# Softmax sums ahead of the value products, reciprocals spread by six 512-column products

### Which function is being tuned?

```python
# layer 0
q, k, v = heads(x @ Wq), heads(ctx @ Wk), heads(ctx @ Wv)
probs = softmax(q @ k.T / sqrt(16))
x = merge(probs @ v) @ Wo + bo + x
# layer 1
hs = mha(x @ Wq, ctx[:, :60] @ Wk, ctx[:, :60] @ Wv)          # 8 heads
ca = ctx[:, 60:]
q1 = einsum('btc,th->bch', ca, Wq_ca)[:, indices]             # 192 channels
hs1 = mha(q1, x, x)                                           # softmax over all 1024 rows
hs2 = mha(hs1 @ Wq, ca @ Wk_ca, ca @ Wv_ca)
out = (hs + hs2) @ Wout + b_out + x
```

### What does the change do?

In both layers the sums of a half are computed in one go after its exponentials and ahead of its value products. The reciprocals are split in a high part (ScalarE) and a low part (VectorE), each written as four 128x128 blocks that hold one column block's 32 rows and zeros elsewhere. The spread becomes six F32R products of 128 rows and 512 columns (three feature tiles, two parts) in place of twelve float32 products of 32 rows and 128 columns. The multiply goes over feature tiles instead of column blocks, and the cast of a tile waits for that tile. The step lists are reordered to match. E0 and E1 are converted to F32R at the start, and some buffers share memory. The changes to layer 1 not shown are those of layer 0; START and LAST are changed like STEADY.

```diff
-           [("sT", 8), ("sT", 9)], [("pv", 0), ("pv", 1), ("pv", 2)])
+           [("sT", 8), ("sT", 9)], [("sums", 0)], [("pv", 0)], [("pv", 1), ("pv", 2)])
...
 START
-         ("reciprocals0", 0, 0), ("normalize0", 0, 0), ("split_o0", 0, 0), ("output0", 0, 0, 0),
+         ("reciprocals0", 0, 0), ("attend0", 0, 0, 5), ("rec_split0", 0, 0), ("attend0", 0, 0, 6), ("normalize0", 0, 0), ("split_o0", 0, 0), ("output0", 0, 0, 0),
...
 STEADY
-          ("values1", 0, 1), ("reciprocals1", 0, 1), ("channel_maxima", 0, 2), ("shift0", 1, 0), ("normalize1", 0, 1),
+          ("sums1", 0, 1), ("reciprocals1", 0, 1), ("rec_split1", 0, 1), ("values1", 0, 1), ("channel_maxima", 0, 2), ("shift0", 1, 0), ("normalize1", 0, 1),
...
-          ("project1", 1, 0, 2), ("naturals", 1, 0, 0), ("attend0", 1, 1, 4), ("naturals", 1, 0, 1),
-          ("reciprocals0", 1, 1), ("naturals", 1, 0, 2), ("naturals", 1, 0, 3), ("maxima1", 1, 0, 0),
-          ("maxima1", 1, 0, 1), ("maxima1", 1, 0, 2), ("blocks1", 1), ("maxima1", 1, 0, 3), ("normalize0", 1, 1),
-          ("split_o0", 1, 1), ("shift1", 1, 0), ("output0", 1, 1, 0), ("scores1", 1, 0, 0), ("output0", 1, 1, 1),
-          ("scores1", 1, 0, 1), ("scores1", 1, 0, 2), ("scores1", 1, 0, 3), ("values1", 1, 0), ("reciprocals1", 1, 0),
-          ("normalize1", 1, 0), ("split_o1", 1, 0), ("output0", 1, 1, 2), ("split1", 1, 1), ("output1", 1, 0, 0),
+          ("project1", 1, 0, 2), ("naturals", 1, 0, 0), ("attend0", 1, 1, 4), ("blocks1", 1), ("reciprocals0", 1, 1),
+          ("attend0", 1, 1, 5), ("rec_split0", 1, 1), ("attend0", 1, 1, 6), ("normalize0", 1, 1), ("naturals", 1, 0, 1),
+          ("naturals", 1, 0, 2), ("naturals", 1, 0, 3), ("maxima1", 1, 0, 0), ("split_o0", 1, 1), ("maxima1", 1, 0, 1),
+          ("maxima1", 1, 0, 2), ("maxima1", 1, 0, 3), ("output0", 1, 1, 0), ("shift1", 1, 0), ("scores1", 1, 0, 0),
+          ("output0", 1, 1, 1),
+          ("scores1", 1, 0, 1), ("scores1", 1, 0, 2), ("scores1", 1, 0, 3), ("sums1", 1, 0), ("reciprocals1", 1, 0),
+          ("rec_split1", 1, 0), ("values1", 1, 0), ("normalize1", 1, 0), ("split_o1", 1, 0), ("output0", 1, 1, 2), ("split1", 1, 1), ("output1", 1, 0, 0),
...
+        recH, recL = sb("recH", [P, QT, P], F32R), sb("recL", [P, QT, P], F32R)
...
+        def wait_spread(eng, b, layer, s):
+            if s:
+                (R0, R1)[layer].wait_full(eng, b, "rec", 0, 2)
+            elif layer:
+                R0.wait_full(eng, b, "rec", 1, 2)
+            elif not (isinstance(b, int) and b == 0):
+                R1.wait_full(eng, b - 1, "rec", 1, 2)
...
 ScalarE
+            def rec_split(b, layer, s, rec):
...
+                wait_spread(act, b, layer, s)
+                for c in range(QT):
+                    nc.scalar.activation(recH[:, c], rec[:], ACT.Copy, scale=group_rows[:, c:c + 1]).then_inc(rec_hi, 1)
...
             def split_o0(b, s):
-                act.wait_ge(sums0_read, (b * 2 + s) * 2 + 2 + 1)
-                for t in range(3):
+                for t in range(3):
+                    R0.wait_read(act, b, "rec", s, t)
                     nc.scalar.copy(q0H[:, t], o0[:, t]).then_inc(o0_hi, 1)
...
 VectorE
+            def rec_split(b, layer, s, rec):
...
+                wait_spread(dve, b, layer, s)
+                for c in range(QT):
+                    dve.wait_ge(rec_hi, spreads(b, layer, s) * QT + (c + 1))
+                    nc.vector.scalar_tensor_tensor(recL[:, c], rec[:], group_rows[:, c:c + 1], recH[:, c].bitcast(F32),
+                                                   ALU.mult, ALU.subtract).then_inc(rec_lo, 1)
...
             def normalize0(b, s):
-                for c in range(QT):
-                    o = o0[:, :, P * c:P * c + P]
...
-                    ins = nc.vector.tensor_tensor(o, o, rec.rearrange("p (t c) -> p t c", t=3), ALU.mult)
...
+                for t in range(3):
+                    R0.wait_read(dve, b, "pv", s, t)
+                    R0.wait_full(dve, b, "rec", s, t)
+                    R0.read(nc.vector.tensor_tensor(o0[:, t], o0[:, t], R0.bank("rec", s, t)[:], ALU.mult), "rec", s, t)
...
 TensorE
-                    for p in pairs_of(t):
+                def sums():
+                    pe.wait_ge(sums0_read, u + 1)
+                    for p in range(PAIRS0):
+                        R0.wait_read(pe, b, "sT", s, p)
                         for c in range(QT):
                             last = nc.tensor.matmul(sums0[32 * c:32 * c + 32, 0:P], OH0[:, p],
                                                     P0[:, p, P * c:P * c + P], start=(p == 0),
...
+            def spread_reciprocals(ring, b, layer, s, E):
+                n = spreads(b, layer, s) * QT + QT
+                pe.wait_ge(rec_hi, n)
+                for t in range(3):
+                    e = E[:, P * t:P * t + P]
+                    products(ring, b, ("rec", s, t), P, [(e, rec[:].rearrange("p c q -> p (c q)")) for rec in (recH, recL)],
+                             lo=None if t else (1, rec_lo, n))
+
             def normalize0(b, s):
-                for c in range(QT):
...
-                    for t in range(3):
-                        last = nc.tensor.matmul(dst[:, P * t:P * t + P], E0[32 * c:32 * c + 32, P * t:P * t + P],
-                                                rec0[32 * c:32 * c + 32], start=True, stop=True)
...
+                spread_reciprocals(R0, b, 0, s, E0)
```

More of the change, by code:

```diff
@@ L138, in ring0_order @@
         yield ("maxT", s)
-        yield from ((what, s, i) for part in ATTEND0 for what, i in part)
+        yield from ((what, s, i) for part in ATTEND0 for what, i in part if what != "sums")
         yield from (("rec", s, t) for t in range(3))
@@ L214 @@
           ("channel_maxima", 0, 11), ("split0", 1, 1), ("attend0", 1, 0, 4), ("channel_shift", 0),
-          ("reciprocals0", 1, 0), ("normalize0", 1, 0), ("channel_values", 0, 0), ("split_o0", 1, 0), ("channel_values", 0, 1), ("channel_values", 0, 2), ("output0", 1, 0, 0),
+          ("reciprocals0", 1, 0), ("attend0", 1, 0, 5), ("rec_split0", 1, 0), ("attend0", 1, 0, 6), ("normalize0", 1, 0),
+          ("channel_values", 0, 0), ("split_o0", 1, 0), ("channel_values", 0, 1), ("channel_values", 0, 2), ("output0", 1, 0, 0),
           ("output0", 1, 0, 1), ("channel_values", 0, 3), ("channel_values", 0, 4),
@@ L236 @@
         ("scores1", 1, 1), ("channel_maxima", 3), ("scores1", 1, 2), ("channel_maxima", 4), ("scores1", 1, 3),
-        ("channel_maxima", 5), ("values1", 1), ("channel_maxima", 6), ("reciprocals1", 1), ("channel_maxima", 7),
-        ("normalize1", 1), ("channel_maxima", 8), ("split_o1", 1), ("channel_maxima", 9), ("channel_maxima", 10),
+        ("channel_maxima", 5), ("sums1", 1), ("reciprocals1", 1), ("rec_split1", 1), ("values1", 1), ("channel_maxima", 6),
+        ("channel_maxima", 7), ("normalize1", 1), ("channel_maxima", 8), ("split_o1", 1), ("channel_maxima", 9), ("channel_maxima", 10),
         ("output1", 1, 0), ("channel_maxima", 11), ("output1", 1, 1), ("channel_shift",), ("output1", 1, 2),
@@ L254 @@
 LOADS_OF = LOADS[0:6], LOADS[6:8], LOADS[8:]
-CONSTS = ("bo0", "bo1", "ident", "OH0", "OH1", "E0", "E1", "mKB0", "mKB1", "mCAS")
+CONSTS = ("bo0", "bo1", "ident", "OH0", "OH1", "mKB0", "mKB1", "mCAS")
 CONTEXT = ("ctxD", "Wk0", "Wk1", "Wkca", "Wvca", "m8", "Wq1T", "Wv0", "Wv1", "mV0", "mV1", "tok")
@@ L294, in layers @@
         ones1 = loaded("ones1_sb", "ones1", [P, PAIRS1, P])
+        E0, E1 = loaded("E0_sb", "E0", [P, 3 * P]), loaded("E1_sb", "E1", [P, 3 * P])
         const = {k: sb(f"{k}_sb", list(a[k].shape)) for k in CONSTS}
-        bo0, bo1, ident, OH0, OH1, E0, E1, mKB0, mKB1, mCAS = (const[k] for k in CONSTS)
+        bo0, bo1, ident, OH0, OH1, mKB0, mKB1, mCAS = (const[k] for k in CONSTS)
         X = sb("X_sb", [P, 3, S])
+        with ExitStack() as inner:
+            raw_tok = inner.enter_context(nc.sbuf_tensor("raw_tok", list(a["tok"].shape), F32))
         GS = sb("GS_sb", [97, S], F32R)
@@ L300, in layers @@
         nmaxT1 = sb("nmaxT1", [P, HALF], F32R)
-        KT0, KTS = sb("KT0", [P, 3, NK]), sb("KTS", [96, PAIRS0, NK])
+        with ExitStack() as inner:
+            KTS = inner.enter_context(nc.sbuf_tensor("KTS", [96, PAIRS0, NK], F32))
+        hs = sb("hs", [CH, 2, H1, D1])
+        KT0 = sb("KT0", [P, 3, NK])
         mKS = sb("mKS", [96, 2])
@@ L313, in layers @@
         nmax0 = sb("nmax0", [P, QT, H0])
-        rec0 = sb("rec0", [P, P])
+        rec0, group_rows = sb("rec0", [P, P]), sb("group_rows", [P, QT])
+        recH, recL = sb("recH", [P, QT, P], F32R), sb("recL", [P, QT, P], F32R)
         with ExitStack() as inner:
@@ L319, in early @@
                 return inner.enter_context(nc.sbuf_tensor(f"early_{name}", shape, dt))
-            raw = {k: early(k, list(a[k].shape)) for k in CONTEXT}
+            raw = {k: early(k, list(a[k].shape)) for k in CONTEXT if k != "tok"} | {"tok": raw_tok}
```

(118 more changed lines are left out.)

2 lines of the change are left out of this document (removed), and 7 rows, old and new, of the table START.

### What did one profiled run look like?

One profiled execution on the slowest core, in us unless ns is written; L12 is line 12 of the kernel. 1 busy time (PEld: TensorE's weight loads), 2 busy tenths in 40 slices (PEclk: granted clock), 3 DMA queues, 4 the chain that ended last, 5 costly groups with the idle time before them and its releaser, 6 DMA issues.

```text
span 755.2 us, 11005 instructions
## 1 busy us (share of the span) xinstructions
PE 653.7 (87%) x3958; PEld 444.0 (59%) x3958; DVE 342.6 (45%) x605; ACT 274.4 (36%) x520; POOL 92.1 (12%) x78
## 2 busy tenths in 40 slices
PE   2996777899989988998999988998999988998895
PEld 1763654675656656675656656665656656664563
DVE  5552460555462444255462444255463454255603
ACT  1223234332334535242334535242333535242161
POOL 5321300022010003022010003022010003000000
PEclk8778897899898989999988979999988979999797
DMA  8945141014100333014100333014100332000002
GB/s 256 225 119 200 51 132 45 1 38 126 41 2 2 94 100 95 1 40 132 34 2 1 93 98 97 1 40 129 38 2 0 89 90 68 1 11 0 1 1 70
DMA packets 35278, 48.43 MB, mean 64 GB/s; under 512 B 13139, under 2 KB 17667, under 8 KB 35232
## 3 DMA queue, kind: packets, MB, share of 16 engines
q1 hardware_dynamic: 33984, 43.03, 21.2%
q0 software_dynamic: 1248, 4.72, 2.0%
HBM read 17.85 MB, written 9.60 MB: 36 GB/s over the span
## 4 chain that ended last, share of the span: by engine, by line
PE 67%; DVE 14%; issue 5%; ACT 5%; DMA 5%; SPq 4%; DVEq 0%; ACTq 0%
PE bank L1121 46%; PE bank L1347 7%; PE bank L1194 3%; DVE cmax L1003 3%; SPq L478 3%; PE bank L1199 3%; DVE nmax L894 2%; DMA loaded_EX<-in_EX 2%; DMA loaded_Wq<-in_Wq 1%; DVE PO L979 1%; PE bank L1222 1%; PE bank L1299 1%; PE bank L1312 1%; ACT q1H L742 1%; PE bank L1251 1%
## 5 line engine op out<-in xcount | busy, mean ns | idle before, releaser
L758 ACT ACTIVATE PO<-bank 128x384 f32<-128x384 f32 x128 | 54.3, 498 | 46.0 <-PE bank L1121 45.7
L684 ACT ACTIVATE loaded_P<-bank 128x512 f32<-128x512 f32 x80 | 43.1, 598 | 60.7 <-PE bank L1121 60.5
L1003 DVE TENSOR_REDUCE cmax<-bank 128x1 f32<-128x512 f32 x96 | 59.5, 675 | 9.0 <-PE bank L1121 8.8
L1347 PE MATMUL bank<-PO,X1N_sb 128*64 128x192 f32 x512 | 57.5, 362 | 0.0
L894 DVE TENSOR_REDUCE nmax<-bank 128x8 f32<-128x512 f32 x64 | 40.6, 683 | 28.6 <-PE bank L1121 28.5
L613 POOL TENSOR_TENSOR XL<-X_sb,XH 128x1024 fp32r<-128x1024 f32 x8 | 18.8, 2348 | 277.9 <-ACT XH L657 277.9
L1121 PE MATMUL bank<-QS,KS_sb 116*128 116x512 f32 x80 | 34.8, 513 | 15.3 <-ACT loaded_P L684 6.5
L1121 PE MATMUL bank<-GS_sb,CAS_sb 96*128 96x512 f32 x96 | 42.1, 493 | 5.3 <-DVE cmax L1003 3.8
L1347 PEld LDWEIGHTS bank<-PO,X1N_sb 128*64 128x64 f32 x512 | 35.2, 148 | 17.0 <-issue 10.6
L940 DVE SCALAR_TENSOR_TENSOR X_sb<-bank,bo_sb,X_sb 128x512 f32<-128x512 f32 x24 | 18.0, 750 | 53.8 <-PE bank L1121 53.8
L1121 PE MATMUL bank<-PO,V_sb 128*128 128x512 f32 x80 | 37.2, 606 | 4.1 <-ACT PO L729 2.6
(11 more groups left out here) (166 smaller groups left out, 1283.0 us busy)
## 6 DMA issues: line engine op xcount, KB each, us to landing
QS<-q0H SPq DMA_DIRECT2D x176, 64.0 KB, 2.0
X_sb<-in_xT POOLq DMA_DIRECT2D x6, 768.0 KB, 6.2
QS<-q0L SPq DMA_DIRECT2D x64, 64.0 KB, 2.0
out_T<-x1T SPq DMA_DIRECT2D x8, 512.0 KB, 2.9
X_sb<-in_xT SPq DMA_DIRECT2D x2, 768.0 KB, 10.0
QS<-nmaxT SPq DMA_DIRECT2D x8, 160.0 KB
scratch_V<-early_V SPq DMA_DIRECT2D x1, 1280.0 KB, 7.4
V_sb<-scratch_V SPq DMA_DIRECT2D x4, 320.0 KB, 3.3
```

The lines of the kernel that those rows point to most:

```text
L684: R0.read(nc.scalar.activation(P0[:, i], R0.bank("sT", s, i)[:], ACT.Exp, scale=SCALE0), "sT", s, i)
L758: R1.read(nc.scalar.activation(PCA[:, n % CSLOTS], R1.bank("csT", p, kt)[:, 0:PC], ACT.Exp, scale=SCALE1), "csT", p, kt)
L1003: R1.read(nc.vector.tensor_reduce(cmax2[:, m, s:s + 1], R1.bank("cmax", m, s)[:], axis=AX.X, op=ALU.max), "cmax", m, s)
L1347: last = nc.tensor.matmul(sums1[64 * i:64 * i + 64, 0:C], X1N[:, kt, head:head + 64], PCA[:, n % CSLOTS, C * i:C * i + C], start=(kt == 0) ...
```

### How long did it take before?

| what | us |
|---|---|
| time, median of 3 runs | 753.44 (750.0 to 758.77) |
| profiled execution, its own time | 757.07 |
| its span | 755.2 |
| TensorE (PE) busy | 653.7 (87%) |
| PE weight loads (PEld) | 444.0 (59%) |
| VectorE (DVE) busy | 342.6 (45%) |
| ScalarE (ACT) busy | 274.4 (36%) |
| GpSimd (POOL) busy | 92.1 (12%) |
| mean granted TensorE clock | 0.898 |

### Faster or slower?

New time over old: 0.9587, so faster.

| | before | after |
|---|---|---|
| time, median | 751.97 us (4 runs) | 722.87 us (4 runs, 720.71 to 724.77) |
| ratio, 95% interval | | 0.9587, 0.9545 to 0.9629 |
| profiled execution, its own time / its span | 757.07 / 755.2 us | 722.94 / 721.2 us |
| TensorE busy | 653.7 us | 628.0 us |
| TensorE idle (span less busy) | 101.5 us | 93.2 us |

The account below looks back on a forecast made before the run. The prediction took TensorE, busy for 87% of the span, to bound the kernel. Its terms, 9 + 5 + 5 - 3 = 16 us gained, gave about 737 us, 8 times in 10 between 727 and 748.

Parts of the forecast that it names:

- Sums ahead of the value products: Both layers: value products run while the reciprocal is inverted and split; nearly all 9 us of TensorE's waits gone.
- Shorter spread products: Spread in each of 16 halves: six products last 1.6 us instead of 1.92 us, 0.3 us less each, 5 us gained.
- the eight small operations: Per half, four on ScalarE and four on VectorE, 1 us on each engine, mostly under value products; charged within 3 us.
- Casts by tile: Tail of a half: casts run behind multiplies by tile, the last ends some 1.1 us earlier; 5 us gained.
- The moved steps: Layer 1's moved shift step is followed at once by scores; charged within the 3 us.
- The strongest way to the other side: Shared split buffers and in-order queues delay value copies and channel maxima over 1 us a half; about 758 us; slower chance 0.07.

### Why was the prediction right in direction and half in size?

The main cause of the 29 to 31 us (751.97 to 722.87 us; by the ratio 0.9587, 754.15 to 723.0 us) is the order of steps, above all the softmax sums ahead of the value products, so that TensorE no longer stands idle for the reciprocal. In layer 0 those waits had cost more than their length, since TensorE ran at 1.2 GHz behind them (granted clock 0.54 to 0.55). The order of steps alone, with the old spread products, took 729.28 us against 754.15: 25 us. That the sums and not the moved steps of layer 1 carry it is shown by two kernels with the new spread: with the sums ahead and those steps in their old place it took 717.24 us (ratio 0.9495), with the whole old order 760.25 us (1.0073). With the casts held back to the last multiply the changed kernel took 729.27 us, so casts by tile are worth 4 to 6 us, and the new products against the old ones, in the same order, nothing that the runs could show (729.27 against 729.28).

- **Sums ahead of the value products, "nearly all 9 us gone".** The waits did go, and this is the step that failed: they were priced at the length of the idle rows, 4.2 + 5.0 us, and TensorE's clock, which fell behind some of them, was put at nothing. The order alone measured 25 us. The median time at half clock fell from 137 to 102 us with it; at 0.32 us for each, the slope over 19 executions of the kernel before, that is an estimate of 11 us. Idle time fell by 12 us in its trace: the 9 us of waits for the reciprocal and 7 us of waits for the casts of layer 0 (8.6 to 1.4 us) went, and some others grew.
- **The clock was not in the sum at all.** In the trace of the kernel before the granted clock was 0.54 or 0.55 in the 7.4 to 7.6 us behind each of the three reciprocal waits of layer 0 in the loop, and 1.00 at the same places after the change; 34 equal products took 7.57 us at 0.55 and 5.49 us at 1.00. With products of no use added in the waits of the kernel before, it did more work and took 747.75 us instead of 754.15 (ratio 0.9887, 0.9806 to 0.9968), so the clock is a cause. The clock does not fall behind every wait. It was 1.00 behind the three of layer 1 in the loop, and with 8.9 us of waits for the reciprocal put back in the changed kernel, ahead of the value products, the time rose by 11 to 13 us, most of it their length, and the clock stayed at 1.00 behind five of the six in the loop. By the Trainium skill, "TensorE: Matmul & The Clock Gate", Terms, the penalty is about the throttled time times (1 - K/N), where K/N is the share of the clock that is passed, so one half of the time at 1.2 GHz. This kernel measured less: 0.31 in the stretch of equal products and 0.32 over executions.
- **Shorter spread products, 5 us gained, less 3 us for the eight small operations.** Six products do follow each other at 0.23 us in place of 1.9 us for twenty-four records, but together with the split nothing was left of it (729.27 against 729.28 us), where the prediction had 2 us. The four operations of a half took 1.28 us on ScalarE and 1.14 to 2.81 us on VectorE, where 1 us on each had been estimated. Busy time fell by 9 us and idle time rose by 10 us. In the old order the same split made the kernel slower than before (760.25 us, 25 us of waiting for the high part).
- **Casts by tile, 5 us.** The size is right, 4 to 6 us, but not the wait that it was read from. The 8.6 us of waiting for the casts of layer 0 were already down to 1.4 us in the kernel with the new order and the old casts, and with casts by tile but layer 1's steps in their old place they stood at 7.9 us, so the moved steps hid them, not the tiles; holding the casts back in the changed kernel brought 1.1 us back there and 2.8 us in layer 1. In part the size is luck.
- **The moved steps.** The prediction saw the shift step followed at once by scores and charged it within its 3 us. Putting layer 1's steps of the second half back took 717.24 us against 722.87: that part of the change costs about 5 us, more than the charge.
- **The strongest way to the other side**, queues delaying value copies by 1 us a half, did not come: TensorE was idle for 0.0 us ahead of the value products of both layers, against 6.8 us (one wait at the start) and 4.1 us before.

Step by step from one kernel to the other the differences are 25, 0 and 6.4 us; they add up to 31 us by construction, so the sum is no test of its own. The range (727 to 748 us) ended 4 us above the measured 722.87 because the largest term was read as idle time only. What stays open is why, in the loop, the clock fell behind the waits of layer 0 and not behind those of layer 1: only one execution of each kernel has a trace with the clock by stretches, and falls moved between kernels also where nothing had been changed, as among the channel maxima.

### What carries over to other kernels?

Price an idle gap of TensorE by the granted clock in the stretch behind it, not only by its length: look whether the clock fell there, compare the same products at both levels and take the difference. A gap of the same length elsewhere may cost its length alone. Put an independent block of products between a producer and its consumer on other engines, and check that the other engines' new operations end under that block before counting on them. When steps are moved, look at what each had been hiding, and try the old place of each moved group by itself.

### What did the runs show of the hardware?

- The clock fell in a kernel whose TensorE is 87% busy, behind gaps of 1 to 2.4 us between products (granted 0.54 to 0.66 behind six of them), and did not fall behind three others of 1.08 us. Products whose results nobody reads, put in such gaps ahead of the spread of layer 0, kept it at 2.4 GHz in one of three stretches behind it (1.00 against 0.55) and part of the time in the other two (0.74 against 0.54, 0.61 against 0.55).
- In the second half of a batch one low-part operation of VectorE (two inputs in SBUF, 128x128) took 2.02 us, where the median is 0.35 us. It started at 444.43 and so ended at about 446.45, next to the end (446.30) of a GpSimd multiply of 96x1536 that had started at 443.55. The Trainium skill, "GPSIMD Engine Reference", Specifications, has GpSimd's SBUF interfaces shared with VectorE, with contention for VectorE instructions of two SBUF inputs; the rows agree with that. The same multiply ran beside the four low-part operations in three halves, and there they took 2.55 to 2.81 us together, against 1.14 to 1.23 us in the thirteen others. No run here took the GpSimd operation away.
- Executions of one kernel on one chip differed by over 1% (751.45 to 762.11 us over 13 of the kernel before), and the longer ones tended to have the lower granted clock (0.901 and 0.904 in the two longest).
